# A two-layer graph network on one core: a query job issued sooner, two weights loaded in quarters, edge ranges read elsewhere, the last copies and store in halves

## The chip, the cores and the metric

The kernel runs on one core of one Trainium2 chip. The metric is device time in microseconds (us), taken from runs of the whole kernel; smaller is better. Five engines work side by side, each from its own list of instructions: TensorE (PE in the profile), VectorE (DVE), ScalarE (ACT), GpSimd (POOL) and SyncE (SP). They meet only through semaphores. Transfers are issued by SP, ACT or POOL (SPq, ACTq in the rows) and done by DMA engines.

## The reference

1024 nodes with 512 features, 16384 edges, two layers; cut to what matters here:

```python
xn = _layernorm(x)
x = x + gnn0(xn, edges) + mix0(xn)        # gnn0: softmax((xn Wq + bq)(xn Wk + bk).T / sqrt(512) where an edge, else -1e6) @ v
x = x + ffn0(_layernorm(x))
xn = _layernorm(x)
x = x + gnn1(xn, edges) + mix1(xn)        # gnn1: two graph transformer layers, 8 heads, softmax over the edges of a node
x = x + ffn1(_layernorm(x))               # ffn1: decodes four nibbles from features, three small MLPs, writes 2 x 16 features
```

Edges may repeat, so both graph parts use a 1024 x 1024 matrix of edge counts, made once.

## The kernel before, in words

**The order of the work** is written out by hand, as a list of jobs for PE. Each job fills one of four PSUM slots, in turn (`job_table`, `SLOT`, lines 170 to 183): a job may begin when the job that had its slot before has been evacuated by DVE or ACT. Each engine's program walks the same list and does its part.

**Start** (`BEFORE_COUNTS`, PE lines 2018 to 2133). SP loads the edge indices, then wqT and wkT (1 MB each, one DMA each), then x in four DMAs of two tiles, then winT, the bias rows, wq, wk, v0 and small things. PE computes the ranges of edges of each 128 nodes (`bounds`, `before`), then M = Wq Wk^T in two jobs of 512 x 512 halves (`M`), `wqk` (mixer weights), the transposes of the normed rows (`xT0`, four jobs), `b0`, `kq`, then `q0` (two jobs of M^T xn^T), with `qtr`, `ekt`, `kx`, `qsT` between and after. DVE takes the layernorm statistics of eight tiles (line 1316), ACT writes the normed rows XN (line 864). M, the transposes and the weights are each split into a rounded part (ACT: MR, wqkR, X0R) and the rest (DVE: ML, wqkL, X0L), and a product of two split operands takes three matmuls (`parts`, line 1931). DVE also reduces a column of wq against a bias row (`wcol`, line 1340), which ACT puts into wqkR; `kq` needs wqkR, wqkL and the first two X0R and X0L.

**Edge ranges.** The loops over edges run from registers. PE, DVE and ACT each read 24 numbers (three for each of eight groups t of 128 nodes) with `value_load` (`read_bounds`): PE inside M, DVE 12 ahead of the statistics and 12 after the maximum of the keys, ACT between its copies. A read is an instruction of that engine, and what stands behind it waits.

**Counts** (`counts`, t = 0 to 7). DVE makes one-hot rows of the edges of group t, PE multiplies them; jobs of layer 0 (`v0`, `mixout`, ...) stand between the groups (`BETWEEN`).

**Attention** of the graph transformer (twice, l = 0 and 1; `attention_order`, lines 61 to 95). 64 units of scores (128 nodes of one head), taken in pairs: PE makes the scores of two units (`score`, rows KS,QS), DVE masks and takes the maximum (line 1702), ACT takes the exponential, then the unit is transposed by PE (`turn`) or by DVE with a round trip through DRAM (`flip`, line 1713; SP issues `blocks<-FL` and four `PT<-blocks`), and every fourth unit PE sums over the neighbours (`agg`, rows PT,XN). Eight `q` jobs (12 matmuls each, rows SXR/XTL with W2R/WL) make the queries of a head ahead of its scores. SP loads the output weight (`go`) into a weight slot once q job 7 is full.

**Tail.** `fT` transposes the nibble features in two jobs, copied by DVE and ACT to FT; eight `hid` jobs (relu by DVE and ACT alternately, lines 1870 and 1197), two `y` jobs, copied to YS, two `yT` jobs of transposes, then DVE picks and adds to X, and ACT stores the last 128 columns in one DMA of 512 KB (line 1201).

## Time and profile before

| what | value |
| --- | --- |
| median of 3 runs | 977.11 us (976.74 to 978.25) |
| profiled execution, its own time | 977.35 us |
| span of its trace | 975.4 us, so 1.95 us lie around it |
| PE busy | 922.3 us, 95% of the span |
| DVE, ACT, POOL busy | 67%, 51%, 26% |
| DMA | 117.13 MB, mean 120 GB/s |

The profile is of one execution. Its page gives busy shares, the chain of work that ended last (followed back from the last instruction to what released it) and the costliest groups. The timeline lists instructions in order of time, with what ended the idle time before each in brackets. Runs of like instructions stand in one row with their count; times of a row are its start and the time from its start to its end.

### The profile page before, as it was taken

Reading aid. Unit: us, or ns where it says so; the run is one execution under the profiler, and the core shown is the slowest. Engines: PE = TensorE matmul, PEld = TensorE weight load, DVE = VectorE, ACT = ScalarE, POOL = GpSimd, SP = SyncE. Lnnn points to the kernel's source line nnn. Section 1 sums busy time; section 2 is a strip of 40 time slices with the busy share of each in tenths; the row PEclk is TensorE's granted clock in tenths of the full one; section 3 lists DMA queues with packets and bytes.
Section 4 is the critical chain, followed back from the end, with each engine's and each line's share of the span. In section 5 each row is a group of like instructions: output and inputs, shape, how many; then the busy total and the mean of one; then the engine's idle time right before and its main releaser. Section 6 shows DMA issues by size and latency. Waiting matters only on the chain.

```text
span 975.4 us, 15293 instructions
## 1 busy us (share of the span) xinstructions
PE 922.3 (95%) x5288; PEld 675.6 (69%) x5296; DVE 651.7 (67%) x1115; ACT 499.8 (51%) x787; POOL 251.8 (26%) x133
## 2 busy tenths in 40 slices
PE   5999999999999999999999999999999999999936
PEld 2745555788887886887677767777876776777634
DVE  4765757557868424527888876377388888745695
ACT  1655544554743422416656567436376666652464
POOL 2000000399963052130000019322201000572200
PEclk9999999999999999999999999999999999999969
DMA  9201010000200031035899996111069999830202
GB/s 324 98 1 43 5 40 23 1 1 1 87 1 11 1 130 44 14 125 161 285 289 286 290 284 212 44 44 44 1 197 303 286 296 288 253 106 14 85 1 87
DMA packets 73266, 117.13 MB, mean 120 GB/s; under 512 B 8876, under 2 KB 50028, under 8 KB 72686
## 3 DMA queue, kind: packets, MB, share of 16 engines
q1 hardware_dynamic: 69854, 114.08, 36.6%
...
q8 instruction: 42, 0.69, 0.3%
q14 instruction: 26, 0.21, 0.1%
...
## 4 chain that ended last, share of the span: by engine, by line
PE 81%; DVE 7%; issue 3%; DMA 2%; ACT 2%; POOL 2%; SPq 1%; ACTq 0%; DVEq 0%; POOLq 0%
PE slots L1919 73%; PE slots L2006 8%; SPq L618 1%; POOL WL L731 1%; DMA W<-in_wkT 1%; DMA blocks<-FL 1%; POOL X L753 1%; DVE XT L1615 1%; DMA PT<-blocks 1%; DVE FL L1713 1%; DVE X L1804 1%; DVE XT L1652 0%; DVE PT L1870 0%; DVE SM L1781 0%; ACT KRR L1109 0%
## 5 line engine op out<-in xcount | busy, mean ns | idle before, releaser
L1919 PE MATMUL slots<-PT,XN 128*64 128x256 f32 x1024 | 117.6, 382 | 2.8 <-DMA PT<-blocks 2.7
L1919 PE MATMUL slots<-KS,QS 64*128 64x512 f32 x768 | 107.2, 406 | 5.6 <-DVE nm L1702 5.1
L1919 PEld LDWEIGHTS slots<-PT,XN 128*64 128x64 f32 x1024 | 72.8, 137 | 44.6 <-issue 14.2
L778 POOL TENSOR_TENSOR QS<-QF,QS 128x512 fp32r<-128x512 f32 x16 | 20.7, 1293 | 297.2 <-ACT QS L1059 297.2
L1043 ACT ACTIVATE SM<-SM,nm 128x1024 f32<-128x1024 f32 x64 | 73.3, 1145 | 45.1 <-DVE nm L1702 45.0
L1919 PEld LDWEIGHTS slots<-KS,QS 64*128 64x128 f32 x768 | 72.3, 184 | 28.0 <-issue 14.8
L1702 DVE CUSTOM_DVE_ANT_0 SM<-slots,MASK 128x1024 f32<-128x1024 f32 x64 | 75.4, 1213 | 11.8 <-PE slots L1919 11.7
L1043 ACT ACTIVATE PT<-PT,nm 128x1024 f32<-128x1024 f32 x64 | 73.4, 1146 | 14.2 <-DVE nm L1702 12.7
L1702 DVE CUSTOM_DVE_ANT_0 PT<-slots,MASK 128x1024 f32<-128x1024 f32 x64 | 75.2, 1212 | 4.2 <-PE slots L1919 4.1
L1919 PE MATMUL slots<-PT 128*128 128x512 bf16 (+3 forms) x384 | 76.0, 367 | 1.9 <-DVE PT L1534 0.9
L1919 PEld LDWEIGHTS slots<-PT 128*128 128x128 bf16 (+2 forms) x392 | 35.3, 115 | 45.4 <-DVE PT L1422 21.9
L1713 DVE STREAM_TRANSPOSE FL<-SM 128x1024 f32<-128x1024 f32 x48 | 59.2, 1239 | 10.0 <-DMA blocks<-FL 9.8
L1422 DVE TENSOR_SCALAR PT<-PT 128x1024 bf16<-128x1024 f16 x148 | 64.4, 480 | 1.1 <-PE slots L1919 1.0
L821 ACT ACTIVATE PT<-slots 128x1024 f32<-128x1024 f32 x48 | 48.8, 1017 | 19.3 <-PE slots L2006 13.0
L711 POOL TENSOR_SCALAR PT<-PT 128x1024 f32<-128x1024 bf16 x8 | 8.4, 1048 | 180.8 <-ACT PT L941 180.2
L2006 PE MATMUL slots<-ident,PT 128*128 128x128 f32 x356 | 46.1, 274 | 0.2 <-DVE PT L1254 0.2
L2006 PEld LDWEIGHTS slots<-ident,PT 128*128 128x128 f32 x356 | 40.0, 140 | 8.6 <-issue 4.4
L1420 DVE TENSOR_SCALAR PT<-PT 128x128 bf16<-128x128 f16 x61 | 15.3, 250 | 38.8 <-PE slots L1919 38.5
L1919 PE MATMUL slots<-SXR,WL 128*128 128x512 f32 x104 | 40.8, 393 | 0.0
L1919 PE MATMUL slots<-WL,XTR 128*128 128x512 f32 x96 | 37.7, 392 | 0.0
L1713 DVE STREAM_TRANSPOSE FL<-PT 128x1024 f32<-128x1024 f32 x28 | 34.7, 1239 | 0.8 <-DMA blocks<-FL 0.6
L821 ACT ACTIVATE AG<-slots 128x256 f32<-128x256 f32 x32 | 12.3, 383 | 43.7 <-PE slots L1919 43.7
...
## 6 DMA issues: line engine op xcount, KB each, us to landing
blocks<-FL SPq DMA_DIRECT2D x76, 512.0 KB, 4.1
...
X<-in_x SPq DMA_DIRECT2D x4, 512.0 KB, 11.6
W<-in_wout SPq DMA_DIRECT2D x2, 1024.0 KB, 6.3
W<-in_gq SPq DMA_DIRECT2D x2, 1024.0 KB, 5.1
W<-in_gk SPq DMA_DIRECT2D x2, 1024.0 KB, 5.2
spill<-X SPq DMA_DIRECT2D x4, 512.0 KB, 2.6
...
```

Source lines behind the costliest of these rows:

```text
L618: sp.dma_start(PTr[32 * j:32 * j + 32, n // 4 % 2, n % 2, half:half + 4, :, :].rearrange("p b s q -> p b (s q)"), a["blocks"][i % 4, :, 25 ...
L731: nc.gpsimd.tensor_tensor(REST[name][:], split_source(pool, name), ROUNDED[name][:].bitcast(fp32), ALU.subtract).then_inc(w_split, 1)
L753: nc.gpsimd.tensor_tensor(X[:, t, :], X[:, t, :], row("L1_mix_bout"), ALU.add).then_inc(x1_biased, 1)
L778: nc.gpsimd.tensor_tensor(QS[:, j % 2, 1, :], QF[:], QS[:, j % 2, 0, :].bitcast(fp32), ALU.subtract).then_inc(q_split, 1)
L821: nc.scalar.activation(dst, src, ACT.Copy).then_inc(act_evacuated, 1)
L1043: nc.scalar.activation(SMs[n % SMB], SMs[n % SMB], ACT.Exp, bias=nm[:, n % 8:n % 8 + 1], scale=-1.0, accum_out=ls[:, pair % 2, 2 * t + e:2 ...
L1420: nc.vector.tensor_scalar(dstrow[:, b, :], iota[:, t * P:(t + 1) * P], dst_f[:, bass.ds(g + b, 1)], None, ALU.is_equal)
L1422: nc.vector.tensor_scalar(srcrow[:, b, :], iota, src_f[:, bass.ds(g + b, 1)], None, ALU.is_equal).then_inc(onehot_ready, 1)
L1702: nc.vector.tensor_tensor_reduce(out=SMs[n % SMB], in0=src, in1=MASK[:, unit(n)[2], :], scale=-1.0, scalar=-0.1 * NO_EDGE, op0=ALU.add, op ...
L1713: nc.vector.transpose(FL[:, i % FLIP_BUFFERS, :].rearrange("p (j s q) -> p s j q", s=TT, j=4), SMs[n % SMB].rearrange("p (s j q) -> p s j ...
L1919: return nc.tensor.matmul(o_, lhsT, rhs, start=start, stop=stop)
L2006: return nc.tensor.transpose(slot_part, src, ident[0:rows, 0:rows])
```

## The change

It has seven parts.

1. In each of the two attention passes q job 7 is issued right after scores 48 and 49, no longer after 52 and 53. The other q jobs stay.
2. wqT and wkT are loaded in eight DMAs of 256 KB, quarter k of the one and then of the other, each pair with its own semaphore. The first quarter's matmuls of M's first job stand ahead of `before`; the rest take the quarters as they come.
3. Twelve transposes of the identity into the slot of M's second job stand first on PE. PE's 24 reads of edge ranges stand in M's second job (12), in `kq` (6) and in the first `q0` job (6).
4. DVE's first 12 reads move behind the maximum of the keys, and the 12 that stood there go into the counts: six into t = 0 behind its first four one-hot blocks, three behind the loop of t = 2, three behind that of t = 4.
5. ACT rounds M's first job after the fourth normed tile and the second after the sixth (before: both after the eighth). DVE takes the rest of M ahead of `wcol`. ACT copies the keys' exponentials ahead of the queries' exponential.
6. Tail: the copies of fT (both) and of y's second job are split in halves between DVE and ACT; DVE's relus stand ahead of six small operations.
7. The last store goes in two halves, tiles 0 to 3 by ACT and 4 to 7 by SP.

```diff
@@ -72,8 +72,8 @@
-        if n % 8 == 4 and 8 <= n < UNITS - 8:
-            order.append(("q", n // 8 + 1))
+        if n % 8 == 4 and 8 <= n < UNITS - 16 or n == UNITS - 16:
+            order.append(("q", (n + 4) // 8 + 1 if n == UNITS - 16 else n // 8 + 1))
@@ -216,7 +216,7 @@
-        W_ROUND[_n], W_BEFORE[_n] = _i + 1, _names[_i - 1] if _i else None
+        W_ROUND[_n], W_BEFORE[_n] = _i + (_s == 2), _names[_i - 1] if _i else None
@@ -426,6 +426,7 @@
+        wqk_loaded = [sem(f"wqk_loaded{k}") for k in range(FC)]
@@ -470,8 +471,9 @@
-        out_summed, nibbles_added, hid_cleared, w1_split, sum_ready = (
-            sem(n) for n in ("out_summed", "nibbles_added", "hid_cleared", "w1_split", "sum_coefficients_ready"))
+        out_summed, nibbles_added, hid_cleared, w1_split, sum_ready, y_half_copied = (
+            sem(n) for n in ("out_summed", "nibbles_added", "hid_cleared", "w1_split", "sum_coefficients_ready", "y_half_copied"))
+        feature_half_copied = [sem(f"feature_half_copied{q}") for q in range(2)]
@@ -572,8 +574,9 @@
-            for name in ("wqT", "wkT"):
-                load_weight(name)
+            for k in range(FC):
+                for name in ("wqT", "wkT"):
+                    sp.dma_start(wtile(name)[:, k, :], a[name][k * P:(k + 1) * P, :]).then_inc(wqk_loaded[k], 16)
@@ -654,7 +657,9 @@
-            sp.wait_ge(stored, 48)
+            sp.wait_ge(nibbles_added, 1)
+            sp.dma_start(out.rearrange("(t p) d -> p t d", p=P)[:, 4:TT, 0:128], X[:, 4:TT, 0:128]).then_inc(stored, 16)
+            sp.wait_ge(stored, 64)
@@ -855,6 +860,11 @@
+            def round_m(j):
+                src = full(act, "M", j)
+                nc.scalar.activation(MR[:, 2 * j:2 * j + 2, :], src.rearrange("p (c n) -> p c n", c=2), ACT.Copy,
+                                     scale=float(D) ** -0.5).then_inc(m_rounded, 1)
@@ -863,10 +873,8 @@
-            for j in range(2):
-                src = full(act, "M", j)
-                nc.scalar.activation(MR[:, 2 * j:2 * j + 2, :], src.rearrange("p (c n) -> p c n", c=2), ACT.Copy,
-                                     scale=float(D) ** -0.5).then_inc(m_rounded, 1)
+                    if t in (3, 5):
+                        round_m(hf)
@@ -895,9 +903,9 @@
+            copy_out(ek, "ekt", 0, lambda s: s[:, 0:256].rearrange("p (t n) -> p t n", t=TT))
...
-            copy_out(ek, "ekt", 0, lambda s: s[:, 0:256].rearrange("p (t n) -> p t n", t=TT))
@@ -1191,15 +1199,19 @@
-            copy_out(FT[:, N:2 * N], "fT", 1)
+            src = full(act, "fT", 0)[:, D:N]
+            nc.scalar.activation(FT[:, D:N], src, ACT.Copy).then_inc(feature_half_copied[0], 1)
+            src = full(act, "fT", 1)[:, 0:D]
+            nc.scalar.activation(FT[:, N:N + D], src, ACT.Copy).then_inc(act_evacuated, 1)
...
-            copy_out(YS[:, N:2 * N], "y", 1)
+            src = full(act, "y", 1)[:, 0:D]
+            nc.scalar.activation(YS[:, N:N + D], src, ACT.Copy).then_inc(act_evacuated, 1)
...
-            act.dma_start(o_v[:, :, 0:128], X[:, :, 0:128]).then_inc(stored, 16)
-            act.wait_ge(stored, 48)
+            act.dma_start(o_v[:, 0:4, 0:128], X[:, 0:4, 0:128]).then_inc(stored, 16)
+            act.wait_ge(stored, 64)
@@ -1308,10 +1320,6 @@
-            for t in range(TT // 2):
-                read_bounds(t)
@@ -1334,6 +1342,14 @@
+            def rest_of_m(j):
+                src = full(dve, "M", j).rearrange("p (c n) -> p c n", c=2)
+                dve.wait_ge(m_rounded, j + 1)
+                nc.vector.scalar_tensor_tensor(ML[:, 2 * j:2 * j + 2, :], src, float(D) ** -0.5,
+                                               MR[:, 2 * j:2 * j + 2, :].bitcast(fp32), ALU.mult, ALU.subtract).then_inc(dve_evacuated, 1)
+            rest_of_m(0)
+            rest_of_m(1)
@@ -1342,11 +1358,6 @@
-            for j in range(2):
-                src = full(dve, "M", j).rearrange("p (c n) -> p c n", c=2)
-                dve.wait_ge(m_rounded, j + 1)
-                nc.vector.scalar_tensor_tensor(ML[:, 2 * j:2 * j + 2, :], src, float(D) ** -0.5,
-                                               MR[:, 2 * j:2 * j + 2, :].bitcast(fp32), ALU.mult, ALU.subtract).then_inc(dve_evacuated, 1)
@@ -1390,7 +1401,7 @@
-            for t in range(TT // 2, TT):
+            for t in range(4):
@@ -1426,9 +1437,14 @@
+                if t == 0:
+                    read_bounds(4)
+                    read_bounds(5)
...
+                if t in (2, 4):
+                    read_bounds(5 + t // 2)
@@ -1855,8 +1871,13 @@
-            copy_out(FT[:, 0:N], "fT", 0)
+            src = full(dve, "fT", 0)[:, 0:D]
+            nc.vector.tensor_copy(FT[:, 0:D], src).then_inc(dve_evacuated, 1)
+            src = full(dve, "fT", 1)[:, D:N]
+            nc.vector.tensor_copy(FT[:, N + D:2 * N], src).then_inc(feature_half_copied[1], 1)
+            for i in range(0, 2 * HG, 2):
+                src = full(dve, "hid", i)
+                nc.vector.tensor_scalar(HT[0:GU, i // 2, 0:N], src[0:GU, :], 0.0, None, ALU.max).then_inc(dve_evacuated, 1)
@@ -1865,10 +1886,9 @@
-            for i in range(0, 2 * HG, 2):
-                src = full(dve, "hid", i)
-                nc.vector.tensor_scalar(HT[0:GU, i // 2, 0:N], src[0:GU, :], 0.0, None, ALU.max).then_inc(dve_evacuated, 1)
...
+            src = full(dve, "y", 1)[:, D:N]
+            nc.vector.tensor_copy(YS[:, N + D:2 * N], src).then_inc(y_half_copied, 1)
@@ -1928,7 +1948,7 @@
-            def parts(dst, lhsT_of, rhs_of, n_k):
+            def parts(dst, lhsT_of, rhs_of, n_k, between=lambda k: None):
@@ -1936,6 +1956,7 @@
+                    between(k)
@@ -2016,19 +2037,33 @@
+            warm = begin("M", 1)
+            for i in range(12):
+                nc.tensor.transpose(warm[:, i % TT * P:(i % TT + 1) * P], ident[:], ident[:])
...
-            ranges = []
-            def read_bounds(t):
-                pe.wait_ge(bounds_made, 1)
-                ranges.append((pe.value_load(bnd_i[t:t + 1, 0:1], min_val=0, max_val=EC - 1),
-                               pe.value_load(bnd_i[t:t + 1, 1:2], min_val=1, max_val=EC + 2 * GC - 1),
-                               pe.value_load(bnd_i[t:t + 1, 2:3], min_val=0, max_val=SHIFT + TT * (EC + GC))))
+            ranges = [[] for _ in range(TT)]
+            limits = ((0, EC - 1), (1, EC + 2 * GC - 1), (0, SHIFT + TT * (EC + GC)))
+            def read_bound(t):
+                wait(bounds_made, 1)
+                n = len(ranges[t])
+                low, high = limits[n]
+                ranges[t].append(pe.value_load(bnd_i[t:t + 1, n:n + 1], min_val=low, max_val=high))
+            def key_query_step(i, k):
+                wait(wqk_loaded[k], 32)
+                for hf in range(2):
+                    c = 2 * i + hf
+                    last = mm(slot_of("M", i)[:, hf * D:(hf + 1) * D], wtile("wqT")[:, k, c * P:(c + 1) * P], wtile("wkT")[:, k, :],
+                              k == 0, k == FC - 1)
+                return last
@@ -2052,15 +2087,11 @@
-                    w_ready(pe, "wqT")
-                    w_ready(pe, "wkT")
-                    for hf in range(2):
-                        c = 2 * i + hf
-                        for k in range(FC):
-                            last = mm(slot[:, hf * D:(hf + 1) * D], wtile("wqT")[:, k, c * P:(c + 1) * P], wtile("wkT")[:, k, :],
-                                      k == 0, k == FC - 1)
-                            if k % 2 == 0:
-                                read_bounds(4 * i + 2 * hf + k // 2)
+                    for k in range(1 - i, FC):
+                        last = key_query_step(i, k)
+                        if i == 1:
+                            for _ in range(3):
+                                read_bound(k)
@@ -2073,7 +2104,8 @@
-                        last = parts(slot[0:97, hs], lambda k: (wqkR[:, k, 0:97], wqkL[:, k, 0:97]), lambda k: (X0R[:, k, hs], X0L[:, k, hs]), FC)
+                        last = parts(slot[0:97, hs], lambda k: (wqkR[:, k, 0:97], wqkL[:, k, 0:97]), lambda k: (X0R[:, k, hs], X0L[:, k, hs]), FC,
+                                     lambda k: read_bound(4 + hf) if k < 3 else None)
@@ -2130,9 +2162,12 @@
-                        last = parts(slot[:, hs], lambda k: (MR[:, k, cs], ML[:, k, cs]), lambda k: (X0R[:, k, hs], X0L[:, k, hs]), FC)
+                        last = parts(slot[:, hs], lambda k: (MR[:, k, cs], ML[:, k, cs]), lambda k: (X0R[:, k, hs], X0L[:, k, hs]), FC,
+                                     lambda k: read_bound(6 + hf) if i == 0 and k < 3 else None)
...
+            begin("M", 0)
+            key_query_step(0, 0)
@@ -2491,6 +2526,7 @@
+                wait(feature_half_copied[i % 2], 1)
@@ -2508,6 +2544,8 @@
+                if j == 1:
+                    wait(y_half_copied, 1)
```

How this moves the instructions at the places that the prediction speaks of:

PE at the start, before: W is the tile of wqT and wkT, QF the prefix sums of `before`, ls the edge ranges that TENSOR_LOAD reads.

```order
L1919 MATMUL slots<-QF 8x1 [waits bnd_made,prefix_sums_made]
L1919 MATMUL slots<-QF 8x1
L1919 MATMUL slots<-W 128x512 [waits w_loaded1,w_loaded0]
L2029 TENSOR_LOAD ls [waits bounds_made]
L2029 ISA x2
L2030 TENSOR_LOAD ls
L2030 ISA x2
L2031 TENSOR_LOAD ls
L2031 ISA x2
L1919 MATMUL slots<-W 128x512 x2
```

And now:

```order
L2042 MATMUL slots<-ident 128x128 [waits const_made]
L2042 MATMUL slots<-ident 128x128 x11
L1939 MATMUL slots<-ident,rl 8x128 [waits minmax_made]
L1939 MATMUL slots<-ident,rl 8x128
L1939 MATMUL slots<-W 128x512 [waits wqk_loaded0]
L1939 MATMUL slots<-W 128x512
L1939 MATMUL slots<-QF 8x1 [waits bnd_made,prefix_sums_made]
L1939 MATMUL slots<-QF 8x1
L1939 MATMUL slots<-W 128x512 [waits wqk_loaded1]
L1939 MATMUL slots<-W 128x512
L1939 MATMUL slots<-W 128x512 [waits wqk_loaded2]
L1939 MATMUL slots<-W 128x512
```

Every two records W were followed by three reads, and all waited for both whole weights; now twelve transposes and the first quarter stand ahead of `before`, each quarter has a wait of its own, and the reads begin only in M's second job.

ACT at the start, before: XN are the normed tiles, MR the rounded M, wqkR the rounded mixer weights.

```order
L861 ACTIVATE rstd<-rstd 128x4 [waits x_var]
L864 ACTIVATE XN<-X,nm,rstd 128x512 [waits x_shift_made]
L864 ACTIVATE XN<-X,nm,rstd 128x512 x3
L861 ACTIVATE rstd<-rstd 128x4 [waits x_var]
L864 ACTIVATE XN<-X,nm,rstd 128x512 [waits x_shift_made]
L864 ACTIVATE XN<-X,nm,rstd 128x512 x3
L868 ACTIVATE MR<-slots 128x1024 [waits psum_full] x2
L871 ACTIVATE wqkR<-slots 128x4x96 [waits psum_full]
```

And now:

```order
L871 ACTIVATE rstd<-rstd 128x4 [waits x_var]
L874 ACTIVATE XN<-X,nm,rstd 128x512 [waits x_shift_made]
L874 ACTIVATE XN<-X,nm,rstd 128x512 x3
L865 ACTIVATE MR<-slots 128x1024 [waits psum_full]
L871 ACTIVATE rstd<-rstd 128x4 [waits x_var]
L874 ACTIVATE XN<-X,nm,rstd 128x512 [waits x_shift_made]
L874 ACTIVATE XN<-X,nm,rstd 128x512
L865 ACTIVATE MR<-slots 128x1024 [waits psum_full]
L874 ACTIVATE XN<-X,nm,rstd 128x512 x2
L879 ACTIVATE wqkR<-slots 128x4x96 [waits psum_full]
L882 ACTIVATE wqkR<-bns 128x4 [waits wcol_made]
```

Both roundings of M stood behind all eight tiles; one now stands behind the fourth and one behind the sixth.

PE late in layer 0's attention, before: the scores of units 48 and 49 (KS,QS, the first row is the rest of them), the turns of 46 and 47 (ident,PT), the scores of 50 and 51, agg 10, the turns of 48 and 49 (ident,SM), the scores of 52 and 53, then q job 7.

```order
L1919 MATMUL slots<-KS_51,QS 128x512 x11
L2006 MATMUL slots<-ident,PT 128x128 [waits probs,dve_evacuated]
L2006 MATMUL slots<-ident,PT 128x128 x7
L1919 MATMUL slots<-KS_51,QS 128x512 [waits dve_evacuated,act_evacuated]
L1919 MATMUL slots<-KS_51,QS 128x512 x11
L1919 MATMUL slots<-PT,XN 64x256 [waits blocks_moved1,blocks_moved2,blocks_moved0,dve_evacuated]
L1919 MATMUL slots<-PT,XN 64x256 x15
L2006 MATMUL slots<-ident,SM 128x128 [waits probs,act_evacuated]
L2006 MATMUL slots<-ident,SM 128x128 x7
L1919 MATMUL slots<-KS_51,QS 128x512 [waits dve_evacuated]
L1919 MATMUL slots<-KS_51,QS 128x512 x11
L1919 MATMUL slots<-SXR,W2R 128x512 [waits act_evacuated]
```

And now:

```order
L1939 MATMUL slots<-KS_51,QS 128x512 [waits q_rounded,q_split,dve_evacuated,act_evacuated]
L1939 MATMUL slots<-KS_51,QS 128x512 x11
L1939 MATMUL slots<-SXR,W2R 128x512 [waits dve_evacuated]
L1939 MATMUL slots<-XTL,W2R 128x512
L1939 MATMUL slots<-SXR,WL_71 128x512
L1939 MATMUL slots<-SXR,W2R 128x512
```

q job 7 (12 matmuls) stood behind scores 52 and 53 and now stands behind 48 and 49, ahead of the turns; by the slot table it takes the slot of score 47, so that scores 54 and 55, which stood behind the slots of 53 and of q job 7, now stand behind those of 52 and 53.

## Rows read from the trace of the kernel before

**Rows 1.** Profile page, section 4: the chain that ended last, by engine.

```profile
PE 81%; DVE 7%; issue 3%; DMA 2%; ACT 2%; POOL 2%; SPq 1%; ACTq 0%; DVEq 0%; POOLq 0%
```

**Rows 2.** Timeline of PE at the start (start us, us, engine line op out<-in xcount).

```profile
10.84 2.05 PE L1919 MATMUL slots<-W 128*128 128x512 f32 x2 [1.59 <-DMA W<-in_wkT]
13.07 15.02 PE L1919 MATMUL slots<-W 128*128 128x512 f32 x30 [0.18 <-issue]
27.93 3.71 PE L1919 MATMUL slots<-MASK,W 128*128 128x96 f32 x32
```

**Rows 3.** Chain of waits in order of time, at the start (start us, us, what).

```profile
36.08 11.25 PE slots L1919 x48
```

**Rows 4.** Timeline of DVE at the start.

```profile
9.55 0.21 DVE L1302 TENSOR_SCALAR PT<-PT 128x140 f32<-128x140 f32 x1
17.41 0.69 DVE L1316 BATCH_NORM_STATS2 st<-X 128x6 f32<-128x512 f32 x1 [7.65 <-issue]
...
26.48 0.69 DVE L1340 CUSTOM_DVE_ANT_0 PT<-MASK,PT 128x512 f32<-128x512 f32 x1
...
30.49 2.35 DVE L1348 SCALAR_TENSOR_TENSOR ML<-slots,MR 128x1024 fp32r<-128x1024 f32 x2 [1.11 <-ACT MR L868]
...
33.67 4.62 DVE L1360 TENSOR_TENSOR X0L<-slots,X0R 128x1024 fp32r<-128x1024 f32 x4 [0.29 <-ACT X0R L877]
```

**Rows 5.** Timeline of ACT at the start.

```profile
22.04 2.93 ACT L864 ACTIVATE XN<-X,nm,rstd 128x512 f32<-128x512 f32 x4 [0.44 <-DVE nm L1323]
...
29.38 1.91 ACT L868 ACTIVATE MR<-slots 128x1024 fp32r<-128x1024 f32 x2
...
32.54 3.77 ACT L877 ACTIVATE X0R<-slots 128x1024 fp32r<-128x1024 f32 x4 [0.28 <-PE slots L2006]
```

**Rows 6.** Timeline of SP's DMA queue at the start.

```profile
2.29 2.40 SPq L579 DMA_DIRECT2D X<-in_x  x4
```

**Rows 7.** DMA issues between 2.2 and 2.5 us: KB each, us to landing.

```profile
X<-in_x SPq DMA_DIRECT2D x1, 512.0 KB, 10.2
```

**Rows 8.** DMA issues between 7.2 and 7.5 us, same columns.

```profile
MASK<-in_wq SPq DMA_DIRECT2D x1, 1024.0 KB, 17.2
```

**Rows 9.** Windows: us, busy PE, PEld, DVE, ACT, POOL, PEclk, DMA share, GB/s.

```profile
10.80:13.00 2.20, 2.05 (x2) 0.50 (x2) 0.00 (x0) 0.00 (x0) 0.00 (x0) 1.00 1.07 377
93.00:97.00 4.00, 3.78 (x12) 1.49 (x13) 2.04 (x5) 0.72 (x2) 0.00 (x0) 0.61 0.63 206
```

**Rows 10.** DMA view of 530 to 580 us, the middle of layer 0's attention.

```profile
DMA packets 9813, 14.44 MB, mean 289 GB/s; under 512 B 1087, under 2 KB 8038, under 8 KB 9807
```

**Rows 11.** Timeline of DVE where the edge counts begin.

```profile
63.17 0.25 DVE L1420 TENSOR_SCALAR PT<-PT 128x128 bf16<-128x128 f16 x1 [3.82 <-PE slots L1919]
```

**Rows 12.** Timeline of PE late in layer 0's attention.

```profile
569.31 1.66 PE L1919 MATMUL slots<-KS,QS 64*128 64x512 f32 x12 [0.39 <-DVE nm L1702]
572.59 3.67 PE L1919 MATMUL slots<-PT,XN 128*64 128x256 f32 x32 [1.62 <-DMA PT<-blocks]
...
577.22 1.65 PE L1919 MATMUL slots<-KS,QS 64*128 64x512 f32 x12
...
582.88 1.66 PE L1919 MATMUL slots<-KS,QS 64*128 64x512 f32 x12
```

**Rows 13.** Timeline of PE at the same place of layer 1.

```profile
829.88 3.67 PE L1919 MATMUL slots<-PT,XN 128*64 128x256 f32 x32 [1.07 <-DMA PT<-blocks]
```

**Rows 14.** Timeline of DVE late in layer 0's attention.

```profile
580.06 1.22 DVE L1702 CUSTOM_DVE_ANT_0 SM<-slots,MASK 128x1024 f32<-128x1024 f32 x1
```

**Rows 15.** Timeline of DVE in the tail.

```profile
955.66 1.22 DVE L1260 CAST FT<-slots 128x1024 fp32r<-128x1024 f32 x1 [1.02 <-PE slots L2006]
...
957.84 4.62 DVE L1870 TENSOR_SCALAR PT<-slots 120x1024 f32<-120x1024 f32 x4
```

**Rows 16.** Timeline of ACT in the tail.

```profile
966.30 1.03 ACT L821 ACTIVATE SM<-slots 128x1024 f32<-128x1024 f32 x1 [1.70 <-PE slots L1919]
971.46 0.38 ACTq L1201 DMA_DIRECT2D out<-X  x1
```

## The prediction

> **What bounds the kernel now.** I read the page's chain first: PE carries 81% of it [rows 1], so what counts is where PE waits, and what ends those waits last. Then the timelines of PE, DVE and ACT over the first 40 us. PE waits for the whole of wkT until 10.84, then makes M until 27.93; after the first two records, which take 1.03 us each, 30 records take 15.02, four in 2.0 us [rows 2]. The reader is to see the same 0.64 us twice: DVE does nothing for 7.65 us, marked "issue", while it makes 12 reads of edge ranges [rows 4], 0.64 each; three reads are 1.92, nearly the 2.0 of four records of M, so M goes at the pace of PE's reads. The statistics therefore begin at 17.41, though the first piece of x, issued at 2.29, landed 10.2 us later [rows 6, 7], at 12.5. From there all is one chain: normed rows, M rounded behind all eight of them (29.38), the first X0R at 32.54 [rows 5], the rests X0L from 33.67 [rows 4], kq at 36.08 [rows 3]. Next the timeline late in the attention, where PE waits 0.39 for DVE and 1.62 for blocks from DRAM in layer 0 [rows 12], 1.07 for blocks in layer 1 [rows 13]; last the tail, where whole copies and one store stand in the chain [rows 15, 16].
>
> **The start.** Without the reads ahead of them the statistics can begin at 12.5. They and both scale steps took 17.41 to 26.48, 9.07 us [rows 4], so DVE is done at 21.6. ACT began the normed rows 4.63 after the first statistics (22.04) and took 2.93 for four [rows 5]: now 17.15 to 20.1. A rounding of M is 1.91/2 = 0.96 [rows 5], to 21.05; about 0.65 goes to the second scale step (0.44 of it is the wait in the row [rows 5], the rest the root), two more rows take 1.47, to 23.2, the second rounding ends at 24.1. DVE's second rest of M (2.35/2 = 1.18) ends at 25.3. wcol, which now stands behind it, took 26.48 until the wait of 1.11 ahead of 30.49 [rows 4], 2.90: to 28.2. Its column goes into wqkR in some 0.2 (an estimate, from a small operation's 0.21 [rows 4]), so X0R starts at 28.4. X0L followed X0R by 33.67 - 32.54 = 1.13, and kq followed X0L by 2.41 [rows 3 to 5]: kq starts at about 32.0, **4.1 sooner**.
>
> PE hides behind this, narrowly. The last quarter lands no sooner than the whole weight did, 10.84. If the step of M's first job that waits for it takes the slow 1.03 a record [rows 2], it ends at 10.84 + 4.1 = 14.9; the second job is four steps of three reads, 8.0: 22.9, and ACT wants it at 23.2. wqk takes 3.71 [rows 2], to 26.6, and the transposes follow in time for 28.4. wq, issued at 7.2 to 7.5, landed after 17.2 [rows 8], at 24.4 to 24.7, and wcol wants it at 25.3. SP issues six DMAs more ahead of x, at 2.40/4 = 0.6 each [rows 6], so x is issued at about 5.9 instead of 2.29; that is still long before its landing, which the queue sets.
>
> The twelve transposes and the first quarter stand ahead of `before`, but only the ranges depend on it, and they are read late now: nothing.
>
> PE's 12 reads in kq and q0: 48 matmuls there take 11.25 [rows 3], so three take 0.70, and a read (0.64) fits behind them. Bounds: 0, and 12 times the 0.08 by which 2.0 exceeds three reads over in M, 1.0. I take **+0.1**. DVE's reads behind the maximum of the keys are as many as before. Six in counts t = 0 cost 3.8, and DVE waits 3.82 for PE there [rows 11]: nothing, and 3.8 if that wait went. Three behind t = 2 and three behind t = 4 are 1.9 each: bounds 0 and 3.8. DVE runs ahead of PE in the counts, as its wait shows [rows 11], so I stay near the lower end: **+0.3**. The start gives -4.1 + 0.1 + 0.3 = **-3.7**.
>
> **The attention.** q job 7 is 12 matmuls, 12 x 0.234 = 2.8 [rows 3]. Put behind scores 48 and 49 it fills the waits of 0.39 and 1.62 [rows 12], 2.01 together; the same 0.39 goes in layer 1, with 1.07 [rows 13], 1.46. But scores 54 and 55 now wait for DVE to drain 52 and 53. In layer 0 that drain ended at 580.06 + 1.22 = 581.28 [rows 14], 4.06 after scores 52 began at 577.22 [rows 12]. Scores 52 now begin 2.8 - 2.01 = 0.8 later, at 578.0, the drain ends at 582.1, and scores 54, which began at 582.88 [rows 12], begin then: -0.8. In layer 1 scores 52 begin 1.34 later, scores 54 5.40 after the old start instead of 582.88 - 577.22 = 5.66 [rows 12]: -0.26. Together **-1.0**. Bounds: -3.5 without the new wait; +0.4 if q job 7's own drain, now ahead of a flip on DVE, delays the blocks by 0.7 (a 512-wide statistic takes 0.69 [rows 4]) in both layers: 1.4 against the 1.0. The load of `go` waits on SP for q job 7, and comes sooner: nothing waits for it there.
>
> **The tail.** DVE's copy of fT takes 1.22, ACT's copies 1.03 [rows 15, 16]. Halved they save up to 0.6, but ACT issues a store just then: -0.3 (bounds 0, -0.6). The six small operations between 955.66 + 1.22 and 957.84 [rows 15] are moved into a later wait of DVE. The copy of y's second job halves 1.03 [rows 16]: -0.5 (bounds -0.3, -0.5). The store was issued at 971.46 [rows 16], 3.9 before the end of the span. Halves on two queues use the same engines; 0.52 MB at 289 GB/s [rows 10] is 1.8 us: bounds 0 and -0.9, and I take -0.1, as no byte less moves. **-0.9**.
>
> **The sum.** -3.7 - 1.0 - 0.9 = -5.6. The profiled execution took 977.35, its span 975.4 and 1.95 around it, 0.24 over the median of 977.11. 977.35 - 5.6 = 971.75, against the median **971.5**.
>
> **Rivals.**
> - *The quarters slow the stream.* Loads at the start run at 377 GB/s [rows 9], the attention's mix of smaller transfers at 289 [rows 10]. 2.1 MB take 5.6 or 7.3: x and wq come 1.7 later, and with them the chain. 971.5 + 1.7 = **973.2**. Against it: the bytes of one row of a weight stay as they are. The Trainium skill, "DMA: Bandwidth & Descriptors", section "Rules for kernel authors", asks for 1 MiB or more in a DMA for the highest bandwidth; by that rule this rival would be the likely one. No row shows a weight loaded in 256 KB. Chance 0.13.
> - *The attention gives nothing.* The new wait takes all that the old ones gave, as it does in layer 1 but for 0.26. **972.5**, and 972.9 at the upper bound. For it: DVE's drains [rows 14] set both. Chance 0.13.
> - *The clock's stretch moves.* Between 93 and 97 us PE was granted 0.61 of its clock [rows 9], a mixture of its two levels, 1.2 and 2.4 GHz: 4 x 0.39 = 1.6 us lost. The counts now come 3.7 sooner against the loads; the stretch can go or come twice. **970.0 or 973.0**. Chance 0.12.
> - *Slower: PE stays at its lower level through M.* PE now works a little, waits for a quarter, and works again, where it worked with hardly a break from 10.84. The first records took 1.03 each though the granted clock reads 1.00 [rows 2, 9], so PE does start slowly. If all of the second job went so, it would be 4 x 4.1 = 16.4, to 31.3, and wqk twice 3.71, to 38.7; wqk ended at 31.64 before, so kq would be 7.1 later: 977.1 + 7.1 + 0.4 - 1.0 - 0.9 = **982.7**. The point from which it decides: M ending at 27.9, five us later than I have it, takes the whole gain. Against it: the third record in a row was already faster. Chance 0.05.
> - *The start gives nothing* because a later wait takes it all (DVE's reads in the counts): about **975.5**, chance 0.05.
>
> **How the numbers follow.** My forecast has 0.52. The range goes down to 971.5 - 1.5 - 0.8 = 969.2 (the clock's stretch gone, and part of the -3.5) and up to 975.0: a slow stream and a lost attention gain (974.2) with most of the reads' upper bound. The cases beyond are the last two and a few sums of two. A run of this kernel can tell 0.2%, 1.95 us, from no change: faster is below 975.15. Forecast, first three rivals: 0.90, less 0.02 for sums of two above it: 0.88. Same takes the last rival and these, 0.07; slower the clock, 0.05.
>
> **What the profile after would show.** Right: statistics from about 12.5, kq near 32, the first roundings of M at 20 and 23, PE without waits between kq and the counts; scores 50 late in the attention without their 0.39 and agg 10 without its wait for blocks, and a new wait for DVE of over 1 us ahead of scores 54; the X add of the tail about 0.8 closer to the start of the tail's transposes. Wrong: statistics after 14 (slow stream), a wait of ACT for M at 23 or of DVE for wq (PE or loads bound the start), kq well after 34, or DVE's one-hots late at t = 5.

## The result, and the profile after

Over 20 runs of each on one chip the changed kernel takes a median of 975.69 us (973.14 to 979.67) and the kernel before 977.75 (975.06 to 980.62). The ratio is 0.9977, 95% interval 0.9968 to 0.9986: faster by 2.2 us, with an interval of 1.4 to 3.1. The direction was forecast; the size was not. 971.5 was predicted and 975.0 was the upper end of the range.

The profiled execution took 975.68 us, its span is 973.8. Its offsets to the profiled execution of before, PE's start of the same work, tell where the time came from and where it went:

| place on PE | before | after | after - before |
| --- | --- | --- | --- |
| `kq` starts | 36.08 | 32.53 | -3.55 |
| first `q0` job | 41.72 | 39.73 | -1.99 |
| counts begin | 62.28 | 60.08 | -2.20 |
| second `mixout` job, behind counts t = 4 | 145.96 | 143.64 | -2.32 |
| fourth `mixout` job, behind counts t = 5 | 154.90 | 153.08 | -1.82 |
| scores 48, layer 0 | 566.24 | 564.65 | -1.59 |
| scores 54, layer 0 | 582.88 | 580.50 | -2.38 |
| agg 12, layer 0 | 594.84 | 593.51 | -1.33 |
| scores 48, layer 1 | 824.07 | 822.97 | -1.10 |
| scores 54, layer 1 | 840.16 | 838.83 | -1.33 |
| agg 12, layer 1 | 852.02 | 851.94 | -0.08 |
| transposes of the tail | 948.52 | 947.62 | -0.90 |

Three steps stand out. 1.56 us go in `kq` alone; what is gained at scores 54 is lost again at agg 12, in both layers; and the -0.08 at the second agg 12 is -0.90 at the tail, though nothing was changed between them. That last step is no gain of the change's: thirty transposes at 929 us took 5.10 in this execution of before and 4.30 in the one of after, and 4.3 as well in two experiments without the new start (q7_alone and tail_alone below). The granted clock there was 0.50 (929 to 931 us) and 0.65 (931 to 933) in this execution of before, and 1.00 in the others.

**The start.** First PE's timeline of the changed kernel, which answers to [rows 2, 3] (start us, us, engine line op, out<-in, count, in brackets the idle time before and what ended it).

```profile
7.06 1.98 PE L1939 MATMUL slots<-W 128*128 128x512 f32 x4 [1.16 <-DMA W<-in_wkT]
...
9.22 12.28 PE L1939 MATMUL slots<-W 128*128 128x512 f32 x28
...
29.40 1.09 PE L2027 MATMUL slots<-ident,XN 128*128 128x128 f32 x8 [1.73 <-DVE wqkL L1363]
31.41 0.84 PE L1939 MATMUL slots<-cols,MASK 128*96 128x1 f32 x8 [0.92 <-DVE X0L L1371]
...
32.53 0.47 PE L1939 MATMUL slots<-X0R,wqkR 128*97 128x512 f32 x1
32.84 0.49 PE L1939 MATMUL slots<-X0L,wqkR 128*97 128x512 f32 x1
33.13 0.63 PE L1939 MATMUL slots<-X0R,wqkL 128*97 128x512 f32 x1
33.55 0.63 PE L1939 MATMUL slots<-X0R,wqkR 128*97 128x512 f32 x1
```

M begins at 7.06 where it began at 10.84, and 28 of its records take 12.28, 0.44 each, where 30 took 15.02 with 24 reads between them [rows 2]. The twelve reads that are left stand in M's second job, the last 16 of these records, and cost nothing there: the last 18 take from 13.62 to the start of `wqk` at 21.34, 0.43 each like the others. So the weights in quarters and the moved reads do on PE what they should. But ahead of `kq` PE now stands still twice, 1.73 us for wqkL and 0.92 for X0L. In `kq` the records then start 0.43 apart from 33.13 on, where before 48 took 11.25 [rows 3], 0.23 each. The windows of the same execution (us, busy PE, PEld, DVE, ACT, POOL, granted clock, DMA share, GB/s) tell why:

```profile
30.40:33.00 2.60, 1.66 (x19) 1.39 (x19) 2.60 (x3) 2.60 (x5) 0.00 (x0) 1.00 0.22 84
33.00:36.00 3.00, 3.00 (x9) 1.94 (x8) 2.96 (x5) 1.63 (x1) 0.00 (x0) 0.50 0.00 0
39.00:60.00 21.00, 21.00 (x92) 12.80 (x91) 9.14 (x19) 7.35 (x9) 0.00 (x0) 1.00 0.00 1
```

PE was granted half of its clock, the lower of its two levels (1.2 GHz), from 33 to 36 us, although it was busy for all of it, and the full 2.4 GHz before and after. `kq` took 39.73 - 32.53 = 7.20 instead of 41.72 - 36.08 = 5.64. The eight steps from 33.13 to 36.49 make 1.50 of this 1.56: they take 3.36, and the same eight took 1.86 before.

DVE's and ACT's timelines answer to [rows 4, 5]:

```profile
13.17 0.69 DVE L1324 BATCH_NORM_STATS2 st<-X 128x6 f32<-128x512 f32 x1 [3.36 <-DMA X<-in_x]
...
24.84 1.22 DVE L1348 SCALAR_TENSOR_TENSOR ML<-slots,MR 128x1024 fp32r<-128x1024 f32 x1 [1.42 <-ACT MR L865]
...
30.12 2.35 DVE L1371 TENSOR_TENSOR X0L<-slots,X0R 128x1024 fp32r<-128x1024 f32 x2 [0.71 <-ACT X0R L885]
```

```profile
17.80 2.93 ACT L874 ACTIVATE XN<-X,nm,rstd 128x512 f32<-128x512 f32 x4 [0.44 <-DVE nm L1331]
20.63 1.00 ACT L865 ACTIVATE MR<-slots 128x1024 fp32r<-128x1024 f32 x1
...
23.73 1.00 ACT L865 ACTIVATE MR<-slots 128x1024 fp32r<-128x1024 f32 x1
...
29.02 2.83 ACT L885 ACTIVATE X0R<-slots 128x1024 fp32r<-128x1024 f32 x3
```

The 7.65 us of "issue" ahead of the statistics are gone; DVE now waits for x itself, and that lands at 13.17, 0.67 later than the 12.5 of before [rows 6, 7]. Everything behind it keeps its predicted distance to within 0.15: M's first rounding at 20.63 (20.1 predicted), the second at 23.73 (23.2), X0R at 29.02 (28.4), `kq` at 32.53 (32.0).

**The attention.** PE's timeline of the changed kernel in layer 0, then in layer 1, which answers to [rows 12, 13]:

```profile
576.29 1.65 PE L1939 MATMUL slots<-KS,QS 64*128 64x512 f32 x12
...
580.50 1.66 PE L1939 MATMUL slots<-KS,QS 64*128 64x512 f32 x12 [1.48 <-DVE nm L1718]
...
593.51 3.67 PE L1939 MATMUL slots<-PT,XN 128*64 128x256 f32 x32 [0.99 <-DMA PT<-blocks]
```

```profile
838.83 1.65 PE L1939 MATMUL slots<-KS,QS 64*128 64x512 f32 x12 [1.48 <-DVE nm L1718]
...
851.94 3.67 PE L1939 MATMUL slots<-PT,XN 128*64 128x256 f32 x32 [1.30 <-DMA PT<-blocks]
```

The waits of 0.39 and 1.62 ahead of scores 50 and agg 10 are gone, and scores 54 wait 1.48 for DVE, as the prediction has it. New is the wait for blocks ahead of agg 12, 0.99 and 1.30: before, agg 12 waited for nothing. SP's queue in layer 0, of the changed kernel and then of before, shows the transfers (the second row is the write to DRAM that agg 12's blocks come from; the third row reads them back):

```profile
578.84 0.43 SPq L575 DMA_DIRECT2D W<-in_go  x1
582.16 0.34 SPq L613 DMA_DIRECT2D blocks<-FL  x1
...
588.90 1.73 SPq L621 DMA_DIRECT2D PT<-blocks  x4
```

```profile
581.87 0.40 SPq L573 DMA_DIRECT2D W<-in_go  x1
584.53 0.34 SPq L610 DMA_DIRECT2D blocks<-FL  x1
...
589.96 1.75 SPq L618 DMA_DIRECT2D PT<-blocks  x4
```

The 1 MB of `go` is issued 3.03 us sooner than before. The write behind it is issued 2.37 sooner, but SP can read it back only 6.74 later, where it took 5.43 before. The load of `go` stands ahead of this write in both kernels. What changed is what the load itself meets: before, it left 2.1 us after SP had issued the reads of the flip ahead, and landed 5.6 us later; now it leaves 0.04 us after them and lands 9.0 us later, at 587.8 instead of 587.5.

**The tail.** DVE and then ACT, which answer to [rows 15, 16]:

```profile
954.77 0.69 DVE L1875 CAST FT<-slots 128x512 fp32r<-128x512 f32 x1 [1.02 <-PE slots L2027]
955.64 0.69 DVE L1877 CAST FT<-slots 128x512 fp32r<-128x512 f32 x1 [0.18 <-PE slots L2027]
```

```profile
955.27 0.60 ACT L1203 ACTIVATE FT<-slots 128x512 fp32r<-128x512 f32 x1 [0.49 <-ACT X L1196]
...
965.21 0.60 ACT L1211 ACTIVATE SM<-slots 128x512 f32<-128x512 f32 x1 [1.70 <-PE slots L1939]
970.10 0.46 ACTq L1213 DMA_DIRECT2D out<-X  x1
```

The halves take 0.69 and 0.60, as a whole took 1.22 and 1.03. From the tail's transposes to the end of the span 0.7 is gained. Of it 0.46 lies ahead of the end of DVE's add to X, where the prediction names 0.8.

### The profile page after: what moved, and what is told of

Its sections match the earlier page's. It is cut to its first block, busy times and chain, and to the rows that moved or that the text cites. A ratio compares the mean times of both kernels' runs of the same rounds, so it can differ in the third digit from the quotient of the medians.

```text
span 973.8 us, 15335 instructions
## 1 busy us (share of the span) xinstructions
PE 922.8 (95%) x5308; PEld 676.8 (70%) x5308; DVE 654.8 (67%) x1117; ACT 499.8 (51%) x788; POOL 252.0 (26%) x133
## 4 chain that ended last, share of the span: by engine, by line
PE 80%; DVE 8%; issue 3%; DMA 3%; ACT 2%; POOL 2%; SPq 1%; ACTq 0%; DVEq 0%; POOLq 0%
PE slots L1939 73%; PE slots L2027 7%; DMA blocks<-FL 1%; POOL WL L736 1%; POOL X L758 1%; DVE XT L1631 1%; DMA X<-in_x 1%; DMA PT<-blocks 1%; DVE st L1324 1%; DVE X L1820 1%; SPq L579 0%; DVE XT L1668 0%; DVE PT L1880 0%; DVE SM L1718 0%; DVE SM L1797 0%
```

## The experiments

Each kernel was timed beside the kernel before on the same chip; not all of them on one chip, so they are compared by their ratios. All sixteen, with the mean granted clock of their runs where it matters:

| kernel | median us (runs) | before, same chip | ratio, 95% interval | clock |
| --- | --- | --- | --- | --- |
| start_alone | 976.14 (12) | 977.98 | 0.9984, 0.9972 to 0.9997 | 0.987 |
| q7_alone | 978.70 (12) | 977.98 | 1.0011, 0.9998 to 1.0023 | 0.989 |
| tail_alone | 977.40 (12) | 977.98 | 0.9994, 0.9983 to 1.0005 | 0.990 |
| no_q7 | 974.37 (12) | 977.98 | 0.9969, 0.9957 to 0.9981 | 0.988 |
| q7_go_late | 976.65 (12) | 976.68 | 1.0000, 0.9984 to 1.0016 | |
| q7_go_51 | 987.24 (6) | 979.52 | 1.0080, 1.0057 to 1.0103 | |
| small_go | 978.04 (12) | 977.58 | 1.0001, 0.9988 to 1.0015 | |
| q7_small_go | 975.73 (12) | 977.58 | 0.9980, 0.9966 to 0.9994 | |
| filled | 973.51 (12) | 976.68 | 0.9969, 0.9957 to 0.9980 | 0.990 |
| after_filled | 975.60 (12) | 978.12 | 0.9977, 0.9960 to 0.9994 | 0.989 |
| filled_read | 972.01 (5) | 976.68 | 0.9953, 0.9936 to 0.9970 | 0.989 |
| filled_x | 971.44 (6) | 976.68 | 0.9952, 0.9935 to 0.9969 | 0.991 |
| filled_x30 | 972.51 (6) | 978.12 | 0.9943, 0.9922 to 0.9965 | 0.991 |
| no_warm | 974.55 (10) | 978.12 | 0.9964, 0.9949 to 0.9979 | 0.990 |
| whole_loads | 983.31 (6) | 978.12 | 1.0042, 1.0021 to 1.0064 | 0.982 |
| best_q7 | 986.10 (6) | 979.52 | 1.0065, 1.0046 to 1.0084 | 0.983 |

### The parts one at a time

The theory: the start and the tail gain less than predicted, and the moved query job gains nothing or costs. The rival: the query job gains what was forecast, and the start is the whole shortfall.

start_alone has parts 2 to 5 of the change on the kernel before, tail_alone parts 6 and 7, q7_alone part 1:

```diff
-        if n % 8 == 4 and 8 <= n < UNITS - 8:
-            order.append(("q", n // 8 + 1))
+        if n % 8 == 4 and 8 <= n < UNITS - 16 or n == UNITS - 16:
+            order.append(("q", (n + 4) // 8 + 1 if n == UNITS - 16 else n // 8 + 1))
```

no_q7 is the changed kernel with these lines turned back.

> The kernel before with parts 2 to 5 of the change alone (loads in quarters, reads elsewhere, roundings of M sooner), no q job moved, tail as before. My theory from the two traces: kq begins 3.5 us sooner, but PE has then stood still twice, is granted its lower level for about three us of kq, and q0 begins only 2.0 sooner; the reads behind counts t = 4 cost 0.3 more: -1.7 us in all. The prediction's account: -3.7.

> The kernel before with part 1 alone. My theory: scores 54 begin 0.8 (layer 0) and 0.25 (layer 1) sooner behind a new wait of 1.4 us for DVE, but agg 12 then waits for the blocks of flip 51, whose transfers do not come sooner, so that by agg 12 nothing is left: 0, between -0.3 and +0.5 us. The prediction's account: -1.0, still there at agg 12.

> The kernel before with parts 6 and 7 alone. My theory, as predicted: -0.9 us between the tail's transposes of features and the end, of which hid -0.2, the second yT -0.4, the rest at the store. A rival: halves save nothing, since each half has a fixed cost and the store moves as many bytes: above -0.3.

> The changed kernel with q job 7 put back behind scores 52 and 53. My theory: as fast as the changed kernel or up to 0.5 us faster, about -2.5 us against before; agg 10 waits for blocks again, agg 12 no longer. The prediction's account: 1.0 us slower than the changed kernel.

The start alone gives 1.6 us (0.3 to 2.7), the tail alone 0.6 with an interval that takes in nothing, and the query job alone costs 1.1, from a gain of 0.2 to a loss of 2.2: the forecast gain of 1.0 lies outside. no_q7 points the same way from the other side: without the moved job the change gives 3.0 instead of 2.2, though these two intervals overlap. In its trace agg 12 waits for blocks too, 0.29 and 0.30 in the two layers, so the blocks have little to spare even where the job stays. In q7_alone's trace scores 54 of layer 0 begin at 582.06 after a wait for DVE of 1.48, 0.82 sooner than before, and agg 12 then waits 1.77 for its blocks and is 0.96 later than before. The rival falls; the start's shortfall stays.

### Why the moved query job does not pay

Two causes could lengthen the blocks' way: the load of `go` that stands ahead of them on SP's queue and in the DMA engines, or DVE, whose drain of the query job now stands ahead of a flip (the prediction's bound of +0.4). q7_go_late and q7_go_51 are q7_alone with the load issued later:

```diff
-                    if n == 49:
+                    if n == 53:
                         load_weight(f"go{l}")
```

and `n == 51` in q7_go_51.

> The run q7_alone with the load of the output weight go (1 MB) issued two flips later, behind the blocks of flips 51 and 53. If that load, which comes two us sooner with q job 7, stands in the way of flip 51's blocks, agg 12 begins 1 us or more sooner in each layer than in q7_alone: 1 to 2.5 us less than q7_alone. The rival, by which the whole of the attention's transfers is the bound whatever their order: within 0.5 of q7_alone.

> The run q7_alone with the load of go issued one flip later than there (behind the blocks of flip 51; q7_go_late had two). If go's place in front of flip 51's blocks is what returns q job 7's gain, and ACT's rounding of go is what returned it in layer 1 of q7_go_late, agg 12 waits under 0.5 us for blocks in both layers and ACT's rounding delays nobody: 0.5 to 1.5 us less than q7_alone, 0 to 0.5 less than before. The rival, by which q job 7's place costs by itself (the wait of 1.48 for DVE): no better than q7_alone.

With the load behind them the blocks of layer 0 come back in 4.1 us (7.5 in q7_alone) and agg 12 waits 0.33 in layer 0 and not at all in layer 1. But now `go` is late, and ACT, which rounds it, waits 1.97, and PE for ACT. ACT and PE of q7_go_late in layer 1:

```profile
854.39 1.91 ACT L840 ACTIVATE W2R<-W 128x2048 fp32r<-128x2048 f32 x1 [1.97 <-DMA W<-in_go]
```

```profile
856.72 1.65 PE L1919 MATMUL slots<-KS,QS 64*128 64x512 f32 x12 [1.51 <-ACT AG L821]
```

The time is that of the kernel before. One flip further to the front it is worst: in q7_go_51 the load leaves right ahead of the reads that agg 12 needs. PE in layer 0:

```profile
596.29 6.63 PE L1919 MATMUL slots<-PT,XN 128*64 128x256 f32 x32 [4.04 <-DMA PT<-blocks]
```

With 4.92 more in layer 1 the kernel is 7.8 us slower. The `agg` behind the wait also takes 6.63 instead of 3.67, at a granted clock of 0.50 from 596 to 602 us. best_q7, which is filled_x (below) with 26 transposes, the moved query job and this place of the load, is 6.4 slower than the kernel before with the same waits (4.76 in layer 0, 5.42 in layer 1). So one megabyte right ahead of a transfer that PE waits for made PE wait 4.0 to 5.4 us each time.

> The run filled_x, its gap filled by 26 transposes, with q job 7 moved as in the change and go one flip later. If moving q job 7 is worth something once go is out of the way, 0.3 to 1.0 us less than filled_x, so 5 to 6 less than before; if not, as filled_x or slower by up to 0.8.

The load's place was thus shown to matter, but not that it is the whole cause. small_go and q7_small_go make the load small instead, the one on the kernel before and the other on q7_alone, the same edit in both. Both leave out three quarters of `go`, which are neither loaded nor rounded nor split, so what they return is not the network's output; PE's matmuls stay. The edit of SP and of ACT (GpSimd's split is cut in the same way):

```diff
+                if name in ("go0", "go1"):
+                    sp.dma_start(wtile(name)[:, 0, :], a[name][0:P, :]).then_inc(w_loaded[s], 16)
...
-                nc.scalar.activation(ROUNDED[name][:], split_source(act, name), ACT.Copy).then_inc(w_rounded, 1)
+                ks = slice(0, 1) if name in ("go0", "go1") else slice(None)
+                nc.scalar.activation(ROUNDED[name][:, ks], split_source(act, name)[:, ks], ACT.Copy).then_inc(w_rounded, 1)
```

> The kernel before, of whose output weight go only the first quarter (256 KB) is loaded and split in each layer; the other three quarters are left out, so its time lies below before by what they cost. Both theories: agg 10 still waits 1 to 1.9 us for blocks; 0 to 3 us less than before.

> The run small_go (three quarters of go left out) with q job 7 moved as in the change. If the load of go in front of flip 51's blocks is what takes q job 7's gain back, agg 12 waits under 0.5 us and this is 1.0 us faster than small_go, as the prediction had it for the move. The rival, by which the new wait of scores 54 for DVE and the blocks themselves take it: between 0.3 faster and 1.0 slower than small_go, with a wait of agg 12 still there.

PE in layer 0, first of small_go, then of q7_small_go:

```profile
581.30 1.66 PE L1923 MATMUL slots<-KS,QS 64*128 64x512 f32 x12
...
593.08 3.67 PE L1923 MATMUL slots<-PT,XN 128*64 128x256 f32 x32
```

```profile
580.74 1.65 PE L1923 MATMUL slots<-KS,QS 64*128 64x512 f32 x12 [1.48 <-DVE nm L1706]
...
592.58 3.67 PE L1923 MATMUL slots<-PT,XN 128*64 128x256 f32 x32
```

Without three quarters of `go` agg 12 waits for nothing, with the moved job as without. q7_small_go is 0.27 behind small_go at scores 48, 0.56 ahead at scores 54, the predicted 0.8, and still 0.50 ahead at agg 12. The move's time turns from a loss into a gain: medians 978.04 and 975.73, 2.3 apart, and ratios of 1.0001 and 0.9980. The size of that gain is not shown: the two intervals overlap, and the profiled executions are 0.2 apart (975.79 and 975.57). DVE's drain of the moved job is there as in q7_alone, so it is not what makes agg 12 wait; the transfer of `go` is. ACT's shorter rounding of `go` can't be, as it begins at 595.94 and 595.45, behind the start of agg 12. The blocks' way is still longer with the moved job, 5.2 and 4.5 us in the two layers against 4.0 and 4.0 in small_go, with a quarter of `go` still ahead of it; in q7_go_late, with all of `go` behind, it is 4.1 and 4.5.

### What the start lost

The theory: the two waits of 1.73 and 0.92 ahead of `kq` are followed by the lower clock. filled is no_q7 with 22 transposes of the identity put where PE stood still:

```diff
             for job in BEFORE_COUNTS:
+                if job == ("xT0", 3):
+                    for i in range(22):
+                        nc.tensor.transpose(slot_of("wqk", 0)[:, D + i % 4 * P:D + (i % 4 + 1) * P], ident[:], ident[:])
                 mixer_step(*job)
```

after_filled has 30 of them on the changed kernel.

> The run no_q7 with 22 transposes of the identity, whose results nobody reads, put on PE ahead of the fourth transpose job of the start, where PE stood still. If the lower level in kq comes from that standing still, kq runs at 1.00 throughout and q0 begins about 1.5 us sooner than in no_q7: 1.5 us less in all. The rival: the level falls for another reason (or transposes do not hold it): nothing.

> The changed kernel with 30 transposes of the identity, whose results nobody reads, on PE ahead of the fourth transpose job of the start: long enough for the later of the landings of x that were seen. My theory: PE stands still for under 0.5 us ahead of kq, kq runs at 1.00 from its first matmul, and q0 begins 1.5 us sooner than in the changed kernel: about 3.6 us less than before in all. The rival, by which other waits take that back: as the changed kernel, 2.1 less than before.

PE's timeline of filled and its windows:

```profile
27.55 2.56 PE L2174 MATMUL slots<-ident 128*128 128x128 f32 x22
29.95 1.04 PE L2027 MATMUL slots<-ident,XN 128*128 128x128 f32 x8
...
32.03 0.47 PE L1939 MATMUL slots<-X0R,wqkR 128*97 128x512 f32 x1
...
32.81 0.40 PE L1939 MATMUL slots<-X0R,wqkR 128*97 128x512 f32 x1
```

```profile
27.50:30.00 2.50, 2.50 (x25) 2.50 (x24) 1.75 (x7) 1.60 (x3) 0.00 (x0) 1.00 1.05 384
33.00:36.00 3.00, 3.00 (x14) 2.11 (x13) 2.93 (x7) 1.12 (x1) 0.00 (x0) 1.00 0.00 0
```

No wait, the full clock from 33 to 36, and the records of `kq` go three in 0.70 again (33.51 is the next). after_filled has the same 1.00 there. no_q7 has 2.16 us of wait and 0.50, start_alone 1.23 and 0.91 and a clock of 0.59. So in the traces the loss in `kq` comes and goes with the wait. In the times it can't be seen: no_q7 and filled have the same ratio, after_filled that of the change. The intervals leave about 1.6 and 1.9 us either way in these two comparisons, so they neither show nor exclude the 1.5 that I expected. The mean granted clock over all runs is higher with the transposes (0.9898 in filled, 0.9891 in after_filled; the kernel before on their chips 0.9890 and 0.9894) than without (0.9869 in start_alone, 0.9875 in no_q7; the kernel before on their chip 0.9900; 0.9874 in the changed kernel), but no gain in time is resolved with it. What the clock's stretch costs over many executions stays open.

Two more edits go on from filled. filled_read moves DVE's three reads of t = 7 from behind the loop of t = 4 to behind its first one-hots:

```diff
+                if t == 4:
+                    read_bounds(7)
...
-                if t in (2, 4):
-                    read_bounds(5 + t // 2)
+                if t == 2:
+                    read_bounds(6)
```

filled_x also issues the first piece of x ahead of the last pair of quarters:

```diff
             for k in range(FC):
+                if k == 3:
+                    sp.dma_start(X[:, 0:2, :], x_v[:, 0:2, :]).then_inc(x_loaded[0], 16)
```

> The run filled with DVE's three reads behind counts t = 4 moved up behind the first four one-hot blocks of t = 4, where DVE waited for PE for over 5 us. If those reads cost PE the 0.3 to 0.4 us that the trace shows behind counts 4, the offset at the third mixer output stays as before it: 0.3 less than filled. The rival: nothing.

> The run filled_read with the first 512 KB of x issued ahead of the last pair of quarters instead of behind it. If x's landing (13.2) sets the start, the statistics begin about 1.2 us sooner, and kq by as much less what M, now 1.3 later, takes away: 0.5 to 1.0 us less. The rival, by which PE's M bounds the roundings: nothing or up to 0.5 more.

The reads cost somewhat more than forecast in the traces: between the `mixout` jobs behind counts t = 4 and the one behind t = 5 the offset to before falls back by 0.50 in the changed kernel (-2.32 to -1.82) and by 0.50 in filled (-6.05 to -5.55), and in filled_read it does not (-1.89 at both). filled_read's own trace drew x at 13.60, so that X0L was late, a wait of 0.86 stood ahead of `b0` in spite of the transposes, and the window 33 to 36 shows 0.51 again. In filled_x the statistics begin at 11.31 (DVE):

```profile
11.31 0.69 DVE L1326 BATCH_NORM_STATS2 st<-X 128x6 f32<-128x512 f32 x1 [1.37 <-DMA X<-in_x]
```

and `kq` at 31.88 with a full clock, only 0.15 sooner than in filled, whose statistics began 1.35 later. In filled_x30 `kq` starts at 33.83, behind its 30 transposes. So their traces do not say why their times are the best. With 0.9952 filled_x is the best of this line, beside filled_x30, the same with 30 transposes, at 0.9943. So 4.7 and 5.6 us are gained on the kernel before, where the change gains 2.2: both beat both kernels, though filled_x's interval ends at 0.9969, where the change's begins at 0.9968, and the chips differ.

> The run filled_x with 30 transposes instead of 22 in the gap. Where 22 left a gap when x landed late, 30 do not: the lower level in kq should not come in any run. 4.5 to 5.5 us less than before, as filled_x or up to 0.5 less than it.

no_warm is filled_x30 without the twelve transposes that the change puts first on PE. whole_loads is filled with 30 transposes, the two weights in one DMA each, and all of M behind `before`:

```diff
-            for i in range(12):
-                nc.tensor.transpose(warm[:, i % TT * P:(i % TT + 1) * P], ident[:], ident[:])
```

```diff
...
-            for k in range(FC):
-                for name in ("wqT", "wkT"):
-                    sp.dma_start(wtile(name)[:, k, :], a[name][k * P:(k + 1) * P, :]).then_inc(wqk_loaded[k], 16)
+            for name in ("wqT", "wkT"):
+                sp.dma_start(wtile(name), a[name].rearrange("(k p) n -> p k n", p=P)).then_inc(wqk_loaded[0], 16)
...
```

> The run filled_x30 without the twelve transposes of the identity at PE's start. If these bring PE up for M, M ends later without them, by up to 2 us, and the second rounding with it. My theory: the first quarter's records are slow either way and M waits for its quarters: within 0.3 us of filled_x30.

> The run filled with 30 transposes in the gap and with wqT and wkT loaded whole again, so that M's first quarter no longer stands ahead of the ranges' last product. My theory: x lands at 12.5 to 12.7, hardly sooner than in quarters, but M, which begins at 10.8, ends near 26 and holds up both roundings: kq begins 1.5 to 3 us later than in filled, so about 1.5 us less than before in all. A rival, that quarters cost the stream more than they give M: as fast as filled or faster.

Both came out otherwise than I had thought. PE of filled_x30, of no_warm and of whole_loads in M:

```profile
10.44 12.28 PE L1943 MATMUL slots<-W 128*128 128x512 f32 x28
```

```profile
10.51 13.39 PE L1943 MATMUL slots<-W 128*128 128x512 f32 x28
```

```profile
10.54 16.50 PE L1938 MATMUL slots<-W 128*128 128x512 f32 x32 [1.26 <-DMA W<-in_wkT]
```

Without the first transposes 28 records of M take 1.11 us longer, and the kernel is 2.0 slower than filled_x30, where the intervals still overlap. With whole weights x lands at 12.02, sooner than in the kernels with quarters that issue x last (12.66 to 13.65), but M ends at 27.0, and DVE's second rest of M waits for it:

```profile
28.21 1.23 DVE L1347 SCALAR_TENSOR_TENSOR ML<-slots,MR 128x1024 fp32r<-128x1024 f32 x1 [5.33 <-ACT MR L864]
```

`kq` starts 2.1 later than in the kernel before, at 38.15, and the whole is 4.1 slower by the ratio. The 30 transposes (33.05 to 36.49) stand in the way there too, and PE, which stood still for 3.30 and 1.26 ahead of M, was granted 0.50 of its clock from 9 to 15 us, so that part of M's 16.50 is the clock's. The run says what the quarters are worth from above only.

## Why the prediction missed

**The start, -3.7 predicted, -1.6 measured (start_alone).** The path was right: DVE's reads gone from it, x as the new bound, and each step behind x at the predicted distance, so that `kq` came 3.55 sooner instead of 4.1. The 0.5 between them is x: I took its landing as unchanged at 12.5, and it was 13.17. The rival of the slow stream had this mechanism at 1.7 us; the runs show 0.2 to 1.2 (12.66 to 13.65), or 0.6 to 1.6 against the 12.02 of whole_loads, one execution. The Trainium skill, "DMA: Bandwidth & Descriptors", section "Rules for kernel authors", asks for 1 MiB or more in a DMA; x's earlier landing behind whole weights agrees in direction, and the first record of M 3.78 us sooner is what the quarters give in exchange.

The step that failed is what follows: PE "in time" was taken to cost nothing. It was ahead of time, M ending at 21.5 where I had 22.9, as the twelve reads in M's second job did not set its pace (6.9 for its 16 records at 0.43, where I had 8.0). So PE had to stand still ahead of `kq`, and `kq` ran at the lower clock for three microseconds, 1.56 in this execution. That this loss is what the median lacks is argued from the traces and not shown by the times, as filled has no_q7's ratio. I had the lower level as a rival, but in M, from PE's waiting for the quarters, where no execution with quarters showed it (1.00 from 5 to 27 us in all of them). In this execution the lower stretch of [rows 9] only came sooner with the work, 0.51 and 0.64 of the clock in 91 to 93 and 93 to 95 us, where before had 0.50 and 0.72 in 93 to 95 and 95 to 97. The reads in `kq` and `q0` cost nothing (0.1 predicted; three records take 0.70 in filled, which has them, as before), those behind t = 4 cost 0.50 where I had 0.3.

**The attention, -1.0 predicted, a loss of 0.8 to 1.1 by the medians (q7_alone's interval reaches a gain of 0.2).** The two waits went and the wait for DVE came, with -0.79 and -0.23 at scores 54 where -0.8 and -0.26 were worked out. The step that failed is one sentence: that the load of `go` comes sooner and nothing waits for it there. I asked who waits for `go`, and not what waits behind it. The write that agg 12's blocks come from stands behind it, on a round trip that was just in time before. The load now took 9.0 us to land instead of 5.6, the round trip 6.74 instead of 5.43, and PE reached agg 12 sooner. By the medians this is also beyond the rival in which the attention gives nothing, and beyond the bound of +0.4, which looked at DVE.

**The tail, -0.9 predicted, about -0.7 in the trace.** fT's copies gave 0.12 instead of 0.3, the steps from `hid` through y's copies 0.34 instead of 0.5 and the store 0.24 instead of 0.1. ACT's first half of fT at 955.27 waited for ACT itself, for the additions ahead and the issue of a store. tail_alone's 0.6 fits, though its interval can't exclude nothing.

**The sum.** -1.6, +1.1 and -0.6 make -1.1, and the change gave -2.2 (-1.4 to -3.1); the four intervals hold both. Of the distance from the forecast, 975.7 - 971.5 = 4.2, 0.6 is where the sum started: the kernel before has a median of 977.75 in these 20 runs, where I started from 977.11 in three. By the parts measured alone about 2 falls to the attention, 2 to the start and 0.3 to the tail, about 1 more than is left, which the intervals allow.
